# Band masks of the second scores: all by GpSimd, four heads to a select

### What does this kernel compute?

```python
idx = jnp.arange(seq_len)
band = jnp.abs(idx[:, None] - idx[None, :]) <= WINDOW // 2        # WINDOW = 128
mask = jnp.where(band, 0.0, -jnp.inf)
scores = jnp.einsum('bhqd,bhkd->bhqk', q, k) * SCALE + mask
attn = jax.nn.softmax(scores, axis=-1)
out = jnp.einsum('bhqk,bhkd->bhqd', attn, v)
...
x = _layernorm(x + _L0_attn_ref(x, ...))
x = _layernorm(x + _L0_xattn_ref(x, ctx_1024, ...))
x = _layernorm(x + _L0_ffn_ref(x, ...))
```

### Which lines change?

GpSimd masks every group of four heads, with four selects over `[4, width]` in place of four over `[2, width]`, after the last of the four exponentials; a group is taken at step 4g + 4. PE makes no band product for the second scores, and every value product of a local sequence waits for its group's selects. The first scores are as they were.

```diff
--- before.py
+++ after.py
@@ -59,7 +59,6 @@
 PT_RING, W_RING = 8, 9
 NS = 4
 SPLIT0, SPLIT_STEP = 68, 4
-POOL_OF_4 = 2
 BAND_LAG = 1
 W_AHEAD = 8
 DOWN_LAG = 4
@@ -129,17 +128,6 @@
 
 
     return 4 * g + PV_LAG if g < 4 * NJ - 1 else MOE0
-
-
-def pool_bands(pair):
-
-    return pair % 4 < POOL_OF_4
-
-
-def bands_by_pool(pairs):
-
-    return sum(pool_bands(pair) for pair in range(pairs))
-
 
 
 TANH_LAST = 127
@@ -466,23 +454,19 @@
                 if unit >= 2:
                     pe.wait_ge(exp_done, unit - 1)
                 width = q_cols(j, 0)[1]
-                on_band = is_local(j) and not pool_bands(unit // 2)
-                if on_band:
-                    pe.matmul(dst[:, 0:NT * width], ident_b[:, :], band[:, :], start=True, stop=False,
-                              skip_group_check=True)
                 for kt in range(NT):
                     q0 = q_cols(j, kt)[0]
                     last = pe.matmul(dst[:, kt * width:(kt + 1) * width],
                                      k_stack[j % NS][0:KT_ROWS, h, kt * P:(kt + 1) * P],
                                      q_stack[j % NS][0:KT_ROWS, h, q0:q0 + width],
-                                     start=not on_band, stop=True, skip_group_check=True)
+                                     start=True, stop=True, skip_group_check=True)
                 last.then_inc(t_scored, 1)
 
             def weigh_values(j, g):
 
                 pe.wait_ge(exp_done, H * j + 4 * g + 4)
-                if is_local(j) and bands_by_pool(2 * (4 * j + g) + 2):
-                    pe.wait_ge(banded, bands_by_pool(2 * (4 * j + g) + 2))
+                if is_local(j):
+                    pe.wait_ge(banded, 4 * j + g + 1)
                 if g == 0:
                     pe.wait_ge(v_ready, j + 1)
                 if g % 2 == 0 and j >= 1:
@@ -1089,18 +1073,15 @@
                 pool.tensor_tensor(w_gu_lo[:, cols], w_gu[:, k % 2, :], w_gu_hi[:, cols].bitcast(F32),
                                    ALU.subtract).then_inc(gu_split, 1)
 
-            def keep_band(pair):
-
-
-                if not pool_bands(pair):
-                    return
-                pool.wait_ge(exp_done, 2 * pair + 2)
-                at = 2 * pair % PT_RING
+            def keep_band(group):
+
+                pool.wait_ge(exp_done, 4 * group + 4)
+                at = 4 * group % PT_RING
                 for first, width, base, sign in ((0, HALF, HALF, 1), (HALF, P, 0, -1), (BAND, P, 0, 1),
                                                  (BAND + P, HALF, 0, -1)):
-                    cols = probs[:, at:at + 2, first:first + width]
+                    cols = probs[:, at:at + 4, first:first + width]
                     last = pool.affine_select(out=cols, in_=cols, compare_op=ALU.is_ge, fill=0.0, base=base,
-                                              pattern=[[0, 2], [sign, width]], channel_multiplier=-sign)
+                                              pattern=[[0, 4], [sign, width]], channel_multiplier=-sign)
                 last.then_inc(banded, 1)
 
             def gated(m):
@@ -1123,8 +1104,8 @@
                                        out_bias[:, 0, :].unsqueeze(1).to_broadcast([P, B * NT, D]),
                                        ALU.add).then_inc(res_ready, 1)
                     pool.wait_ge(pool_step, 6)
-                if n % 2 == BAND_LAG % 2 and 0 <= n - BAND_LAG < B * H:
-                    keep_band((n - BAND_LAG) // 2)
+                if n % 4 == (3 + BAND_LAG) % 4 and 0 <= n - 3 - BAND_LAG < B * H:
+                    keep_band((n - 3 - BAND_LAG) // 4)
                 for name, j in tasks_at(n, "pool"):
                     task(name, j)
                 for k in range(NE // 2):
```

### Where does the old version spend its time?

How to read it: one execution, slowest core, us unless ns; L and a number is a source line. 1 busy time by engine, 2 the same in 40 slices (tenths; PEclk the granted TensorE clock), 3 DMA queues, 4 the chain that set the end, 5 groups by cost and what they waited for, 6 DMA issues and landing times.

```text
span 283.6 us, 5783 instructions
## 1 busy us (share of the span) xinstructions
PE 245.0 (86%) x1968; PEld 182.0 (64%) x1968; DVE 174.5 (62%) x469; ACT 133.9 (47%) x305; POOL 127.1 (45%) x222
## 2 busy tenths in 40 slices
PE   2569679999998896995996879999999999999992
PEld 1334346667676574663464445777888999999990
DVE  1106643666866887586776898786566774834632
ACT  3313034474664564473574556665666346333330
POOL 4333515442754463450771720435423564674761
PEclk9997975899999999599898899999999999999997
DMA  6474965631015207447416204333231333259400
GB/s 181 119 175 91 245 172 129 160 96 35 20 42 139 62 28 158 110 165 194 110 47 157 77 5 116 77 80 71 79 55 55 77 118 81 85 112 139 109 21 18
DMA packets 23282, 28.42 MB, mean 100 GB/s; under 512 B 2644, under 2 KB 20436, under 8 KB 21972
## 3 DMA queue, kind: packets, MB, share of 16 engines
q1 hardware_dynamic: 22716, 27.78, 39.6%
q10 hardware_dynamic: 536, 0.26, 0.4%
HBM read 24.01 MB, written 3.74 MB: 98 GB/s over the span
## 4 chain that ended last, share of the span: by engine, by line
PE 58%; DMA 18%; DVE 8%; issue 6%; POOL 4%; SPq 4%; ACT 1%; POOLq 0%; DVEq 0%; ACTq 0%
PE ps_s L632 10%; DMA q_stack<-scratch_parts 9%; PE ps_o L495 7%; PE ps_t L475 6%; PE ps_s L452 6%; PE ps_o L650 5%; PE ps_t L632 5%; PE ps_a L557 4%; PE ps_a L650 3%; PE ps_s L446 3%; POOL h_full L1114 3%; DMA scratch_parts<-k_parts 3%; DMA w_gu<-w_gu_dram 3%; DVE row_max L725 2%; PE ps_e L580 2%
## 5 line engine op out<-in xcount | busy, mean ns | idle before, releaser
L725 DVE TENSOR_REDUCE row_max<-ps_s 128x2 f32<-128x384 f32 (+1 forms) x128 | 75.6, 620 | 46.3 <-PE ps_s L452 43.9
L892 ACT ACTIVATE probs<-ps_t 128x384 f32<-128x384 f32 (+1 forms) x128 | 67.9, 544 | 58.7 <-PE ps_t L475 58.1
L452 PE MATMUL ps_s<-k_stack,q_stack 72*128 72x192 bf16 (+1 forms) x256 | 49.4, 277 | 12.6 <-DMA q_stack<-scratch_parts 9.8
L475 PE MATMUL ps_t<-q_stack,k_stack 75*128 75x192 bf16 (+1 forms) x256 | 48.1, 271 | 1.9 <-DMA q_stack<-nm_t 1.7
L452 PEld LDWEIGHTS ps_s<-k_stack,q_stack 72*128 72x128 bf16 x256 | 23.6, 104 | 31.2 <-DMA q_stack<-scratch_parts 10.8
L1114 POOL TENSOR_TENSOR h_full<-q_stack,k_stack 128x256 f32<-128x256 f32 x35 | 25.4, 731 | 23.6 <-DVE q_stack L849 13.2
L632 PE MATMUL ps_s<-y2T_hi,w_gu_hi 128*128 128x256 f32 x94 | 32.8, 349 | 0.8 <-issue 0.6
L495 PE MATMUL ps_o<-probs,v_ones 128*32 128x192 f32 (+1 forms) x512 | 32.7, 376 | 0.0
L475 PEld LDWEIGHTS ps_t<-q_stack,k_stack 75*128 75x128 bf16 x256 | 25.0, 102 | 10.5 <-DMA q_stack<-nm_t 1.9
L1114 POOL TENSOR_TENSOR h_full<-q_stack 128x256 f32<-128x256 f32 x29 | 21.1, 737 | 20.7 <-DVE q_stack L844 10.7
L446 PE MATMUL ps_s<-band,ident_b 128*128 128x384 bf16 x64 | 23.6, 369 | 6.4 <-DMA q_stack<-scratch_parts 4.6
(11 more groups left out here) (140 smaller groups left out, 435.9 us busy)
## 6 DMA issues: line engine op xcount, KB each, us to landing
k_stack<-scratch_parts SPq DMA_DIRECT2D x24, 192.0 KB
q_stack<-scratch_parts SPq DMA_DIRECT2D x8, 576.0 KB
k_stack<-scratch_w SPq DMA_DIRECT2D x35, 128.0 KB, 3.2
q_stack<-scratch_w SPq DMA_DIRECT2D x29, 128.0 KB, 2.9
w_gu<-w_gu_dram SPq DMA_DIRECT2D x9, 256.0 KB, 3.1
scratch_parts<-k_parts SPq DMA_DIRECT2D x24, 64.0 KB
scratch_parts<-q_parts SPq DMA_DIRECT2D x8, 192.0 KB, 2.4
w_down<-w_down_dram SPq DMA_DIRECT2D x1, 1152.0 KB, 6.3
```

What stands on the lines that cost most here:

```text
L452: last = pe.matmul(dst[:, k * width:(k + 1) * width], q_stack[j % NS][0:KS_ROWS, h, qt * P:(qt + 1) * P], k_stack[j % NS][0:KS_ROWS, h, k0 ...
L475: last = pe.matmul(dst[:, kt * width:(kt + 1) * width], k_stack[j % NS][0:KT_ROWS, h, kt * P:(kt + 1) * P], q_stack[j % NS][0:KT_ROWS, h, ...
L725: dve.tensor_reduce(row_max[j % 2][:, qt, 2 * pair:2 * pair + 2], ps_s[unit % 2][:, 0:2 * width].rearrange("p (k w) -> p k w", k=2), AX.X, ...
L892: act.activation(probs[:, unit % PT_RING, 0:width], ps_t[unit % 2][:, 0:width], ACT.Exp, scale=SCALE).then_inc(exp_done, 1)
```

### What were the times without the change?

| what | before |
| --- | --- |
| median of 3 runs | 284.57 us |
| time of the profiled execution | 285.5 us |
| its span | 283.6 us |
| mean granted clock of PE | 0.94 |
| PE busy | 245.0 us (86%) |
| VectorE (DVE) busy | 174.5 us (62%) |
| ScalarE (ACT) busy | 133.9 us (47%) |
| GpSimd (POOL) busy | 127.1 us (45%) |

### What happened to the run time?

Slower: a run takes 4.2% more time than it did.

The changed kernel took 296.49 us (median of 6 executions, 295.52 to 303.05), the kernel before beside it 285.28 us. The ratio is 1.0425, 95% interval 1.036 to 1.049: slower by about 11 us, beyond the top of the range.

A forecast was written before the change was run, and what follows sets the result against it. The prediction took PE to set the local stage's pace. From 284.6 us, -4 for removed band products, +3.5 for select waits and +2.5 for the late query chain gave 286.6; it predicted 286.5 us, range 282 to 291.

The forecast's parts named there:

- The waits on the selects: Local stage, light groups without other tasks: value products 4.0 us apart instead of 3.2, about 5 such groups, +3.5 us.
- groups with projections between them have room: Local stage: groups with projections between their value products were counted as losing no time to the selects.
- The 4 us from the removed band products: Local stage on PE: 32 band products of the second scores removed free about 5.4 us, counted as 4 us gained.
- a later wait for a stack transfer: Local stage: part of the 5.4 us freed falls where PE later waits for a stack transfer, so 4 us counted.
- The late query chain: Low part of cross queries, behind selects of steps 32, 48, 64: about 1.5 us later, two chains delay PE, +2.5 us.

### Why was the prediction wrong?

The changed kernel is slower because PE stands still at the value product (the product of four heads' probabilities with the values) in the odd groups of four heads, the second and fourth of each local sequence. The group's select is queued on GpSimd behind a split of query or key parts, starts about 1 us after the group's last exponential, and takes 1.96 us; PE waited 10.3 us for it in six places. With the wait alone taken away (the same selects on another tile, GpSimd as busy) the local stage, from the first to the last value product of the local sequences, fell from 83.5 to 76.4 us; with these selects left out altogether it was 70.7 us, and 71.6 us in the kernel before. A second part of the loss is PE's lower clock, which is supported and not shown.

**The waits on the selects: right in kind, a third in size.** The prediction counted 2.7 us from the last score to the value product (0.5 of exponential, 2.1 of selects, the handovers), so 4.0 us between two value products, in five groups with no other work, +3.5 us. It was 3.6 us (81.33 to 84.93) and 5.0 to 5.5 us between the products, in all eight odd groups. The selects' own length was priced right, 2.1 against 1.96 us. The failed step is that they were counted as starting at the last exponential: the order of GpSimd's program was not followed through the steps. At step 7 of every sequence and at step 15 of all but the first a split comes ahead of the select and waits for ScalarE's copy; in these seven groups the select started 1.0 to 1.1 us after the last exponential, in the eighth 0.07 us after it. Moving the select ahead of the split made the distance 4.16 us in the first four pairs, nearly the predicted 4.0; the kernel still took 294.45 us, ratio 1.036 [1.020, 1.052], so this order is not the whole loss. The Trainium skill, Perfetto Trace Analysis, section on the Tensor Engine instruction, calls GpSimd a strict FIFO; the trace agrees, with the select at 82.83 us though its input was there at 81.82. That reading also corrects "groups with projections between them have room": the second group of a sequence has them, and PE still waited there, 1.9 us in the first sequence and 1.3 us in the second and third. Over the eight intervals from an even to an odd group the loss was 9.9 us, though 4.0 us of transfer waits went away in them; the prediction had 3.5.

**The 4 us from the removed band products did not come.** The prediction took 5.4 us of PE work as freed and counted 4. With the odd groups left without selects and without products, the ratio to the kernel before was 1.011 [0.989, 1.034]. In its profile PE was busy for 4.0 us less in the local stage, but idle for 3.0 us more, so the stage was 0.9 us shorter. The reason given in the prediction, a later wait for a stack transfer, is not what took the rest: that wait was 7.0 us, and 7.2 in the kernel before. PE's short waits for VectorE and ScalarE grew from 1.9 to 5.6 us. How much of this belongs to the four-head form of the even groups is open (with that form alone the ratio was 1.015 [0.998, 1.032]).

**The late query chain did not add up as predicted.** The prediction put +2.5 us for low parts that start about 1.5 us late behind a select. They were late by nearly that: the first cross query's low part began 2.55 us after its split, and 1.19 in the kernel before. But PE's waits for the stacks' transfers, 7.2 us from 40 to 140 us before, were gone in the changed kernel, since PE itself was late; for the same reason the chain cannot be the main cause there. It is a second limit behind the first: with no wait for the odd selects and GpSimd as busy, the transfer waits were 11.5 us, against 7.0 us with these selects left out. With the select moved ahead of the split they were 5.7 us, no more than before the change.

**What the prediction left out: PE's clock.** After the 1.98 us stall that ends at 84.93 us the granted clock dropped from full to the lower of its two levels, 1.2 GHz. The windows of the changed kernel (PE, weight loads, VectorE, ScalarE, GpSimd busy; clock; DMA):

```profile
80.00:85.00 5.00, 3.02 (x40) 1.93 (x36) 2.93 (x6) 2.35 (x6) 3.52 (x7) 1.00 0.00 0
85.00:90.00 5.00, 5.00 (x38) 4.19 (x39) 1.60 (x4) 1.96 (x4) 2.38 (x5) 0.66 0.29 80
...
120.00:125.00 5.00, 5.00 (x36) 2.93 (x35) 4.25 (x12) 2.59 (x6) 3.23 (x6) 0.50 0.07 18
```

Between 80 and 100 us the kernel before had 1.00, this one 0.91; over the local stage 0.95 and 0.86. PE was busy for 3.5 us more there (68.5 against 65.0) with 29 products fewer, worth 29 x 0.17 = 4.9 us, so the same work took an estimated 8.4 us longer. That is as large as the 8.4 us by which PE's idle time grew, and 8.4 + 8.4 - 4.9 is the 11.9 us of the stage. The lower clock is the candidate that the windows show: in the kernel before, a band product filled 0.16 us of the chain of waits at full clock (at 97.18 us) and 0.32 us at the lower one (at 115.74 us). It is not tied to the selects alone: without the wait for the odd selects the stage still had 0.89, with its longer waits for transfers. The Trainium skill, TensorE: Matmul & The Clock Gate, section on HAM oscillation, describes a kernel whose bursts of products start at the lower clock after each wait for a transfer, waits longer than these. This case's trace shows the lower clock behind shorter waits too, with 1.00 ahead of the stall of 1.98 us and 0.66 behind it. With the idle time filled by about 1 us of extra products the mean clock was 0.922 instead of 0.892 and the ratio 1.029 [1.012, 1.045] instead of 1.0425 [1.036, 1.049]: more work, no more time. The split between stall and clock is thus argued from one profile of each kernel and supported, not settled, also because the mean clock of one and the same kernel varies.

### What carries over to other kernels?

When work moves to an engine that isn't the bottleneck, don't price its busy time but the time from its last input to its consumer, and read that engine's program in order: whatever stands ahead of the moved piece, and waits for something itself, is part of the latency. Joining two pieces of work into one saves fixed cost (2.0 us against 2.5 us of selects for four heads), but puts all of it behind the last input: 1.96 us in place of 1.26 us. Work taken off the busiest engine is not yet time: here 4.0 us less of PE work in the local stage came back as 3.0 us more of idle time.

### What did the hardware show unexpectedly?

In the changed kernel PE made four stalls of 1.87 to 1.98 us at the value products, and its clock over the 6 to 8 us from the end of each was 0.62, 0.76, 0.50 and 0.60; over the 5 to 6 us behind the two stalls of 1.29 us it was 1.00. The clock was low without such a stall just ahead as well (0.50 at 120 to 125 us). In the kernel before, it was low once in the local stage, from about 113 us, behind a wait of 2.8 us for a transfer. PE's mean clock varied from execution to execution of one kernel, 0.896 to 0.948 in the kernel before, and the time from 281.3 to 295.5 us, mostly longer at a lower clock.
